# A latent-attention and feed-forward block on one core: where the tasks, weighted sums and readers stand between the score tiles

## The diff under test

A task's place in a step is now one of seventeen (before or after the block of sums, ahead of each of the eight tiles) instead of four. In the steady bodies all tasks have new places, the blocks of weighted sums have a place of their own in each even step instead of always the one ahead of the third score tile, and ScalarE's and VectorE's other work stands at places listed in two tables. The output projections move from steps 11 and 13 to 9 and 15, the transposes `hT0` and `hT1` from 12 and 15 to 8 and 11, `v0` from 9 to 12, `maxT1` from the middle of step 2 to the head of step 3. The banks of the max and score tiles turn plainly through three; the two places where the turn ran backward are gone. On GpSimd the layer norm of a steady body moves from behind the copies of the rotary rows to near its beginning, and the second addition of the attention's output to the beginning of the next body. The opening and last bodies keep their places. The core of the diff:

```diff
-        AT_HEAD, AT_BLOCK, PAST_BLOCK, AT_END = range(4)
+        ahead, behind = (lambda tile: 2 * tile), (lambda tile: 2 * tile + 1)
+        SUMS_AT = {0: 4, 2: 7, 4: 5, 6: 6, 8: 4, 10: 6, 12: 6, 14: 6}
         FIRST, SECOND = ("open", "nxt", "ln"), ("cur", "nxt", "ln")
...
         STEADY = [
-            (1, AT_BLOCK, "q0", "nxt"), (2, PAST_BLOCK, "maxT1", "cur"), (3, AT_BLOCK, "kvrope", "nxt"),
-            (5, AT_BLOCK, "k0", "nxt"), (6, PAST_BLOCK, "maxT2", "cur"), (7, AT_BLOCK, "q1", "nxt"),
-            (8, PAST_BLOCK, "k1", "nxt"), (9, AT_BLOCK, "v0", "nxt"), (10, PAST_BLOCK, "maxT3", "cur"),
-            (11, AT_BLOCK, "out0", "prev"), (12, PAST_BLOCK, "hT0", "ln"), (13, AT_BLOCK, "out1", "prev"),
-            (14, PAST_BLOCK, "maxT0", "nxt"), (15, AT_HEAD, "v1", "nxt"), (15, AT_BLOCK, "hT1", "ln"),
+            (1, ahead(6), "q0", "nxt"), (3, ahead(0), "maxT1", "cur"), (3, ahead(7), "kvrope", "nxt"), (5, ahead(5), "k0", "nxt"),
+            (6, ahead(7), "maxT2", "cur"), (7, ahead(4), "q1", "nxt"), (8, ahead(4), "k1", "nxt"), (8, ahead(6), "hT0", "ln"),
+            (9, ahead(5), "out0", "prev"), (10, ahead(6), "maxT3", "cur"), (11, ahead(3), "hT1", "ln"), (12, ahead(1), "v0", "nxt"),
+            (13, ahead(7), "v1", "nxt"), (14, ahead(6), "maxT0", "nxt"), (15, ahead(7), "out1", "prev"),
         ]
...
-        def turns(*backward):
...
-        long_steps = (3, 11)
-        sc_turn, sc_ago = turns(*(J * s + 2 for s in long_steps))
-        max_turn, max_ago = turns(*(J * ((s + LEAD) % STEPS) + 3 for s in long_steps))
+        bank_turn = lambda n, at: (TILES * n + at) % 3
...
-        READ_AT = {(2, 0): "q0", (6, 2): "k0", (8, 0): "q1", (8, 3): "k1"}
-        AGGREGATE_AT = (8, 2)
+        VECTOR_AT = {
+            (1, 1): ("aggregates",), (2, 2): ("q0",), (2, 3): ("invert1",), (4, 0): ("cosines",), (4, 1): ("sines",),
+            (4, 2): ("kv_lo",), (6, 3): ("k0",), (7, 3): ("q1",), (8, 2): ("k1",), (10, 0): ("out0",),
+            (10, 3): ("invert0",), (14, 3): ("stats2",), (15, 2): ("stats0",), (15, 3): ("out1",)}
+        SCALAR_AT = {
+            (0, 0): ("h_hi1",), (0, 2): ("sums3",), (2, 1): ("q0",), (3, 0): ("maxT1", "attn_hi0",), (4, 0): ("kvrope",),
+            (5, 2): ("sums0",), (6, 1): ("k0", "attn_hi1",), (6, 3): ("maxT2",), (7, 2): ("q1",), (8, 0): ("k1",),
+            (8, 3): ("hT0",), (9, 1): ("sums1",), (10, 3): ("maxT3",), (11, 1): ("hT1",), (12, 1): ("v0",),
+            (12, 3): ("sums2",), (13, 3): ("v1",), (14, 0): ("maxT0",), (15, 0): ("h_hi0",)}
...
-                        wait(pe, exp_done, TILES * k.b + (at + 1 - sc_ago[at]))
-                        nc.tensor.matmul(ps[:, SCB + sc_turn[at], :], stack[g][0:MROW + 1, 1, j, kt * P:(kt + 1) * P],
+                        wait(pe, exp_done, TILES * k.b + at - 2)
+                        nc.tensor.matmul(ps[:, SCB + bank_turn(k.b, at), :], stack[g][0:MROW + 1, 1, j, kt * P:(kt + 1) * P],
                                          stack[g][0:MROW + 1, 0, j, :], start=True, stop=True).then_inc(sc_full, 1)
 
...
+                    def sums():
+                        if s == 0 and k.prev:
+                            prob_v(k.b - 1, STEPS - 2)
+                            prob_v(k.b - 1, STEPS - 1)
+                        elif k.ffn and s > SINGLE_FROM:
+                            prob_v(k.b, s - 1)
+                        elif s % 2 == 0 and s and k.cur:
+                            prob_v(k.b, s - 2)
+                            prob_v(k.b, s - 1)
+
+                    for i, (j, tile) in enumerate(((0, max_tile), (0, score_tile), (1, max_tile), (1, score_tile), (2, max_tile),
+                                                   (2, score_tile), (3, max_tile), (3, score_tile))):
+                        for name in k.at(s, ahead(i)):
+                            task(k, name)
+                        if i == (SUMS_AT.get(s) if k.steady else 5):
+                            sums()
+                        for name in k.at(s, behind(i)):
+                            task(k, name)
...
+            def steady_part(k, name):
+                part = int(name[-1]) if name[-1].isdigit() else 0
+                if name[:4] == "h_hi":
+                    if part == 0:
+                        h_hi_part(k.b + 2, 0)
+                    elif k.prev:
+                        h_hi_part(k.b + 1, 1)
+                elif name[:4] == "attn":
+                    if k.prev:
+                        attn_hi_part(k.b - 1, part)
+                elif name[:4] == "sums":
+                    if part < NG - 1:
+                        copy_pv(k.b, part)
+                    elif k.prev:
+                        copy_pv(k.b - 1, part)
+                else:
+                    read_task(k, name)
...
-                        wait(act, lo_done, 4 * (k.b + 2))
+                        wait(act, lo_done, 4 * (k.b + 1) + 3)
...
+            def steady_part(k, name):
+                if name[:6] == "invert":
+                    if name == "invert0":
+                        invert_sums(k.b, 0)
+                    elif k.prev:
+                        invert_sums(k.b - 1, 1)
+                elif name == "cosines":
+                    read_kvrope(k, 0)
+                elif name == "sines":
+                    read_kvrope(k, 1)
+                elif name == "kv_lo":
+                    read_kvrope(k, 2)
+                elif name[:5] == "stats":
+                    n = k.b + 3 if name == "stats0" else k.b + 3
+                    for t in (0, 1) if name == "stats0" else (2, 3):
+                        if n <= B:
+                            normed_statistics(n, t)
+                elif name == "aggregates":
+                    if k.kinds == SECOND:
+                        for t in (0, 1, 2, 3):
+                            normed_statistics(2, t)
+                    wait(dve, h_ready, DT * (k.b + 2))
+                    aggregates(k.b + 2)
+                elif name[:3] != "out" or k.prev:
+                    read_task(k, name)
...
@@ -1223,6 +1243,11 @@
                 if k.cur:
                     copy_rope(k.b, NG - 1, k.prev)
                     copy_v(k.b, NG - 1, k.prev)
+                if k.b > 1:
+                    add_attention(k.b - 2, 1)
+                if k.nxt and k.cur:
+                    deviation(k.b + 2)
+                    normalise(k.b + 2, (k.b + 2) % B)
                 if k.prev:
                     attn_lo_part(k.b - 1, 0)
...
-                if k.nxt:
-                    deviation(k.b + 2)
-                    normalise(k.b + 2, k.normalised[0])
+                if k.kinds == FIRST:
+                    deviation(1)
+                    normalise(1, 1)
...
-                if k.prev:
+                if k.ffn:
                     add_attention(k.b - 1, 1)
```

More of the change, by code:

```diff
@@ L197, in adaln_block @@
         OPENING = [
[L198 to L201, removed]
+            (0, ahead(5), "in0", "open"), (1, ahead(5), "in1", "open"), (3, ahead(5), "kvrope", "nxt"),
@@ L202, in adaln_block @@
+            (4, ahead(5), "q0", "nxt"), (5, ahead(5), "k0", "nxt"), (7, ahead(5), "v0", "nxt"), (8, ahead(5), "q1", "nxt"),
+            (9, ahead(5), "k1", "nxt"), (13, ahead(5), "v1", "nxt"), (13, ahead(8), "hT0", "ln"),
+            (14, ahead(0), "hT1", "ln"), (14, ahead(5), "maxT0", "nxt"),
         ]
         STEADY = [
-            (1, AT_BLOCK, "q0", "nxt"), (2, PAST_BLOCK, "maxT1", "cur"), (3, AT_BLOCK, "kvrope", "nxt"),
-            (5, AT_BLOCK, "k0", "nxt"), (6, PAST_BLOCK, "maxT2", "cur"), (7, AT_BLOCK, "q1", "nxt"),
@@ L209, in adaln_block @@
+            (9, ahead(5), "out0", "prev"), (10, ahead(6), "maxT3", "cur"), (11, ahead(3), "hT1", "ln"), (12, ahead(1), "v0", "nxt"),
+            (13, ahead(7), "v1", "nxt"), (14, ahead(6), "maxT0", "nxt"), (15, ahead(7), "out1", "prev"),
         ]
         CLOSING = [
-            (2, AT_BLOCK, "maxT1", "cur"), (6, AT_BLOCK, "maxT2", "cur"), (7, AT_BLOCK, "fw0", "ffn"),
-            (8, AT_BLOCK, "fw1", "ffn"), (9, AT_BLOCK, "fw2", "ffn"), (10, AT_BLOCK, "maxT3", "cur"),
-            (11, AT_BLOCK, "out0", "prev"), (12, AT_BLOCK, "out1", "prev"), (13, AT_BLOCK, "fw3", "ffn"),
+            (2, ahead(5), "maxT1", "cur"), (6, ahead(5), "maxT2", "cur"), (7, ahead(5), "fw0", "ffn"),
@@ L214, in adaln_block @@
+            (8, ahead(5), "fw1", "ffn"), (9, ahead(5), "fw2", "ffn"), (10, ahead(5), "maxT3", "cur"),
+            (11, ahead(5), "out0", "prev"), (12, ahead(5), "out1", "prev"), (13, ahead(5), "fw3", "ffn"),
         ]
@@ L227, in adaln_block, with __init__ @@
         class Body:
-            def __init__(self, b, kinds, normalised=None):
+            def __init__(self, b, kinds):
                 self.b, self.kinds = b, kinds
@@ L233, in __init__ @@
                 self.ln = "ln" in kinds
-                self.normalised = normalised or (b + 2, 0)
+                self.steady = kinds in (SECOND, MIDDLE)
                 self.tasks = tasks_of(kinds)
@@ L283, in on @@
```

(71 more changed lines are left out.)

## What the kernel has to compute

```python
mod = (silu(c) @ wmod).reshape(8, 6, 1, 256)          # sa, ca, ga, sb, cb, gb
h = layernorm(x) * (1 + ca) + sa
kv = h @ w_kv_down                                    # 64 latents
k = concat(kv @ w_kv_up_k, rope(h @ w_k_rope))        # 16 heads of 16 + 16
q = concat(h @ w_q_down @ w_q_up, rope(h @ w_q_rope))
p = softmax(q k^T / sqrt(32))                         # 512 x 512 per head
x = x + ga * ((p @ (kv @ w_kv_up_v)) @ w_out)
h = layernorm(x) * (1 + cb) + sb
x = x + gb * (fwht(silu(h @ W1.T) * (h @ W3.T)) @ W2.T)
```

## The kernel as it stood

| what | value |
|---|---|
| median of 3 runs (lowest to highest) | 807.47 us (807.2 to 809.84) |
| profiled execution | 806.1 us |
| its span | 804.3 us |
| PE, share of the span | 97% |
| DVE | 64% |
| ACT | 55% |
| POOL | 49% |
| granted TensorE clock | 0.999 |
| PE of 65 us in four windows from 155 to 415 us | 63.44, 63.59, 63.56, 63.42 us |
| DVE, ACT and POOL in the window 220 to 285 us | 51.14, 46.13, 40.06 us |

### Profiler output for the unedited kernel

One profiled execution on the slowest core, in us unless ns is written; L12 is line 12 of the kernel. 1 busy time (PEld: TensorE's weight loads), 2 busy tenths in 40 slices (PEclk: granted clock), 3 DMA queues, 4 the chain that ended last, 5 costly groups with the idle time before them and its releaser, 6 DMA issues.

```text
span 804.3 us, 12411 instructions
## 1 busy us (share of the span) xinstructions
PE 776.3 (97%) x4260; PEld 531.9 (66%) x4260; DVE 517.1 (64%) x925; ACT 443.4 (55%) x853; POOL 391.7 (49%) x303
## 2 busy tenths in 40 slices
PE   7899999999999999999999999999999999999997
PEld 4655555655655655655655654479888898988987
DVE  5798787787787787787787775683433425343242
ACT  3367777777777677677677676652413234242331
POOL 3846757557557557557557541453341423334111
PEclk9999999999999999999999999999999999999999
DMA  6703223223223223223223224001010101101010
GB/s 191 194 2 114 77 68 124 67 68 123 68 67 124 67 68 123 68 68 96 69 68 96 69 79 175 14 21 38 4 33 0 33 0 33 33 0 33 0 33 27
DMA packets 44976, 52.99 MB, mean 66 GB/s; under 512 B 14328, under 2 KB 26424, under 8 KB 44928
## 3 DMA queue, kind: packets, MB, share of 16 engines
q1 hardware_dynamic: 43648, 51.75, 20.8%
q10 hardware_dynamic: 1280, 0.62, 0.3%
HBM read 16.39 MB, written 4.47 MB: 26 GB/s over the span
## 4 chain that ended last, share of the span: by engine, by line
PE 79%; ACT 9%; DVE 4%; issue 2%; DMA 2%; ACTq 2%; POOL 1%; SPq 1%; POOLq 0%; DVEq 0%
PE ps L535 28%; PE ps L561 15%; PE ps L654 11%; PE ps L734 11%; PE ps L646 10%; ACT probs_ab L817 4%; DVE maxima L1039 2%; ACTq L858 2%; PE ps L541 2%; ACT probs_c L817 2%; ACT neg_max L856 1%; PE ps L599 1%; DMA wmod_sb<-wmod 1%; DMA stack<-neg_max 1%; ACT h_raw L749 1%
## 5 line engine op out<-in xcount | busy, mean ns | idle before, releaser
L1039 DVE TENSOR_REDUCE maxima<-ps 128x1 f32<-128x512 f32 x512 | 321.0, 681 | 75.9 <-PE ps L646 75.2
L654 PE MATMUL ps<-stack 97*128 97x512 f32 x512 | 216.8, 427 | 8.4 <-ACT probs_ab L817 4.8
L646 PE MATMUL ps<-stack 96*128 96x512 f32 x512 | 207.3, 405 | 5.6 <-DVE maxima L1039 3.7
L817 ACT ACTIVATE probs_ab<-ps 128x512 f32<-128x512 f32 x344 | 187.9, 614 | 39.0 <-PE ps L654 38.5
L654 PEld LDWEIGHTS ps<-stack 97*128 97x128 f32 x512 | 96.3, 189 | 76.9 <-ACT probs_ab L817 34.3
L875 ACT ACTIVATE silu_sb<-ps 128x512 f32<-128x512 f32 x64 | 38.3, 599 | 162.8 <-PE ps L535 162.8
L1183 POOL CAST stack<-rope_rows 48x4096 fp32r<-48x4096 f32 (+1 forms) x32 | 113.1, 3548 | 20.0 <-DMA rope_rows<-r_hi 20.0
L646 PEld LDWEIGHTS ps<-stack 96*128 96x128 f32 x512 | 97.1, 190 | 33.5 <-DVE maxima L1039 17.7
L1105 DVE TENSOR_TENSOR hid<-ps,silu_sb 128x512 f32<-128x512 f32 x64 | 44.2, 690 | 94.9 <-PE ps L535 90.1
L817 ACT ACTIVATE probs_c<-ps 128x512 f32<-128x512 f32 x168 | 93.6, 616 | 17.6 <-PE ps L654 17.5
L561 PE MATMUL ps<-probs_ab,v_ones 128*32 128x512 f32 x688 | 86.8, 599 | 0.0
(11 more groups left out here) (126 smaller groups left out, 1080.3 us busy)
## 6 DMA issues: line engine op xcount, KB each, us to landing
stack<-parts SPq DMA_DIRECT2D x190, 128.0 KB, 2.6
x<-x_in SPq DMA_DIRECT2D x8, 512.0 KB, 4.3
attn<-pv_sb SPq DMA_DIRECT2D x32, 128.0 KB
inv<-inv_dram SPq DMA_DIRECT2D x16, 256.0 KB
out<-x SPq DMA_DIRECT2D x7, 512.0 KB, 3.1
gate_now<-gates_dram SPq DMA_DIRECT2D x16, 128.0 KB, 3.5
wmod_sb<-wmod SPq DMA_DIRECT2D x1, 1024.0 KB, 9.8
w_raw<-w2t SPq DMA_DIRECT2D x1, 1024.0 KB, 6.0
```

The source lines that it names most:

```text
L646: nc.tensor.matmul(ps[:, MAXB + max_turn[at], :], stack[mg][0:MROW, 0, j, qt * P:(qt + 1) * P], stack[mg][0:MROW, 1, j, :], start=True, st ...
L654: nc.tensor.matmul(ps[:, SCB + sc_turn[at], :], stack[g][0:MROW + 1, 1, j, kt * P:(kt + 1) * P], stack[g][0:MROW + 1, 0, j, :], start=True ...
L817: nc.scalar.activation(probs_of(k.b, s)[:, j, :], ps[:, SCB + sc_turn[J * s + j], :], ACT.Exp, scale=SCALE).then_inc(exp_done, 1)
L1039: nc.vector.tensor_reduce(out=maxima[mg % 2][:, TT * j + qt:TT * j + qt + 1], in_=ps[:, MAXB + max_turn[at], :], axis=AX.X, op=ALU.max).th ...
```

## Expected

The prediction took TensorE's issue of matmuls to bound the attention stage. Of 5 us lost in each body it counted 1 us saved, 7 us over seven steady bodies, giving 800.5 us, range 792.5 to 808.5 us.

## Measured

Run time went down by 2.8%.

The changed kernel took 785.14 us (median of 4 runs, 784.78 to 788.61) beside 808.12 us for the kernel before on the same chip (four runs): a ratio of 0.9723 (95% interval 0.969 to 0.9756), 23 us faster. The forecast was 800.5 us with a range from 792.5 to 808.5, so the direction was right, the time lies outside the range, and the gain is three times the forecast one.

A forecast was written before the change was run, and what follows sets the result against it.

The forecast's parts named there:

- A body of 60.4 us loses 5 us: Middle attention body: 55.3 us necessary work; about 1.6 us lost at blocks of sums, some 3.4 us waiting for PSUM banks.
- Most such waits will only move: Steady attention bodies: ScalarE and VectorE stay about 80% busy around three banks, so only 1 us a body is saved.
- The plain turn of the three banks gives up a help in two steps: Banks of max and score tiles: dropping the backward places loses a help in two steps; no separate size given.
- GpSimd's new order, with layer norm early, is neutral: GpSimd in steady bodies: no effect claimed, since its layer norm ends steps ahead of the transposes.
- The strongest way to the other side: Step 4 score tiles wait for maxT1's 1.9 us transfer: 0.6 us more a body, about 812 us; slower by over 0.3%: 0.14.

## Looking back

### Why the prediction was right in its direction and wrong in its size

The main cause of the 23 us: in the kernel before, small tasks were issued directly behind long blocks of weighted sums. ScalarE or VectorE, with the reading of such a task next in its queue, stood idle through the block, read the task when PE was back at its tiles, and then emptied the banks of these tiles too late. In the kernel before, issuing six such tasks ahead of their blocks and letting VectorE read one projection two tiles earlier, and nothing else, took the time from 808.5 to 792.72 us (ratio 0.9807): 15.8 us, two thirds of the gain. The changed kernel cures it in its own way, with three of the six tasks ahead of a block and the other three at new places together with their readers. Its last third, 7 us, is spread over other new places, none of which was tried alone.

- A body of 60.4 us loses 5 us, of which 1.6 are fixed and 3.4 are waits for banks. This held. A middle body went to 57.1 us, by 3.3 us, and the gaps of about 0.2 us at each block of sums stayed.
- Most such waits will only move, so that 1 us is saved in each body. This step failed: 3.3 us were saved. It was a guess from how busy ScalarE and VectorE are, put at about 80% (in a middle body of the kernel before VectorE was busy for 79% and ScalarE for 71%), and it should have been read from the places of the waits. Five tasks that followed a block had a loss of 0.35 to 0.76 us behind them, and the engine that reads the task had been idle for 1.0 to 2.2 us just before. An engine that idles for 1.48 us and holds up a tile 1.5 us later has no lack of capacity, it has its work in the wrong order. ScalarE and VectorE have nearly the same busy time after as before (42.6 and 47.7 us in a body before, 43.0 and 47.6 after), and no wait of PE over 0.15 us is left from 100 to 440 us.
- The fear behind that step has its case, though. With the six tasks alone moved, one wait did take a new place: 1.1 us in each body at the transposition of the maxima, which needed the bank that VectorE had not yet read, and the kernel stopped at 801.01 us. One reader set two tiles earlier removed it and gave 8 us more. So a wait can move until task, block and reader have been set together, as the change does.
- The plain turn of the three banks gives up a help in two steps. Wrong. The backward places closed the circle of 64 tiles over three banks at the end of a body. Taken out without anything in their place they cost 15 us (823.78 us); replaced by the changed kernel's turn, which counts on from body to body, they made no difference that can be told (792.15 against 792.72 us).
- GpSimd's new order, with layer norm early, is neutral. In the kernel before it was, with VectorE's aggregates early as well: 809.28 against 809.13 us. It may still be needed by the rest: `hT0` moved from step 12 to step 8, and in the kernel before GpSimd finished the layer norm that `hT0` reads at 261.15 us, 8 us after the matmuls of `k1` in step 8. That is argued from the trace, not run.
- The strongest way to the other side: `maxT1` comes only at the head of step 3, so that score tiles of step 4 wait for its transfer. They did not; its transfer lands in 1.8 us (1.9 to 2.2 us in the kernel before), and no score tile of a steady body waited for it.

The gain was also more fragile than its size suggests. With all places new but the blocks put back to their old place, the kernel took 813.23 us, slower than before: a reader that ScalarE's table has ahead of four exponentials then stood for 2.71 us in each steady body, PE waited 1.43 us, and after five of the seven waits the granted clock was 0.50 for about 3 us.

### What to carry to other kernels

Around a long block on the busiest engine, issue the short tasks ahead of the block, so that their readers on the other engines work under it, or let the reader take the first tile behind the block before it takes the task; and look at each reader's place in its in-order queue for what stands behind it. Where waits are short and regular, sum the extra distance between instruction starts by place instead of the recorded idle time, and ask whether the engine waited for had been idle a moment earlier: if it had, the wait is a matter of order, and setting task and reader anew may win it back, as it did here. When a ring of buffers runs through a loop body whose count is no multiple of the ring, look at the border between two bodies before simplifying the turn.

### What the runs showed of the hardware

A recorded wait of TensorE costs more than it says: at one score tile of the kernel before, which starts 0.59 us after the tile ahead of it while the next one starts 0.34 us after it, 0.46 us are lost against the undisturbed 0.235 us, and only 0.19 us are recorded as idle.

The clock can fall behind one short wait as well. In the changed kernel with its blocks put back to their old place, PE was busy for 1.57 of the 3 us from 280 to 283 us, which held a single wait of 1.43 us, and from 283 to 286 us the granted clock was 0.50, the level of 1.2 GHz, while PE was busy throughout; matmuls of 512 columns then started every 0.43 us instead of every 0.24 us. This followed five of seven such waits; after the other two, equally long, the granted clock stayed at 1.00. In the kernel before with the two backward places of the turn taken out, it fell to 0.50 after waits of 0.40 and 0.81 us, with PE busy for 2.49 of 3.7 us (325.0 to 328.7 us), and once more in the same way; in its other bodies such waits left it at 1.00. The Trainium skill ("TensorE: Matmul & The Clock Gate", Wait — 56ns, not 53.3ns?) gives 426.7 ns from start to start for 512 columns at 1.2 GHz, and this trace agrees with 0.43 us; for 2.4 GHz it gives 215.7 ns, where the tiles here, each with its own weight load, follow each other every 0.23 to 0.24 us.
